# Retention layer with adaLN: order and queues of the first loads, and the second token group's q in halves

### What is the reference?

```python
mod = (silu(c) @ wmod).reshape(B, 6, 1, -1)          # c: (8, 1024)
sa, ca, ga, sb, cb, gb = (mod[:, i] for i in range(6))
h = layernorm(x) * (1 + ca) + sa                     # x: (8, 2048, 1024), f32
q = (h @ W_q.T).reshape(B, T, H, Dh)                 # H = 16, Dh = 64; k and v alike
qk = einsum('bthd,bshd->bhts', q, k)
y = einsum('bhts,bshd->bthd', qk * decay / sqrt(Dh), v)
x = x + ga * (groupnorm(y) @ W_o.T)
h = layernorm(x) * (1 + cb) + sb
x = x + gb * ffn(h)                                  # 64 small units of 16
```

### Which lines change?

The rows x4 to x11 move from SyncE's queue to GpSimd's, which then issues: modulation slices 0 and 1, q weights 0 to 3, x4, x5, q weights 4 to 7, x6 to x11, the iota table, modulation slices 2 and 3, k and v weights. x10 and x11 get buffers of their own (the score tiles `st`, not yet in use). The constants are loaded in pieces: at the start the identities (192 of 704 columns) and the 41 of 425 f32 columns that q needs; the mask and the rest after block 15. The 8 q blocks of group 1 become 16 blocks of 256 columns, tokens of chunks 4 and 5 first (`qa`), then those of 6 and 7 (`qb`), each half scaled on its own (`half`). All later block numbers rise by 8, and the table entries of chunks 4 to 11 and of ScalarE's exponential table are set anew.

```diff
-    seq = [("q", g, h) for g in range(3) for h in range(8)]
+    seq = [("q", 0, h) for h in range(8)]
+    seq += [("qa", 1, h) for h in range(8)] + [("qb", 1, h) for h in range(8)]
+    seq += [("q", 2, h) for h in range(8)]
...
-HTURN_AT = {4: (4,), 5: (5,), 6: (6, 7)}
-HTURN_AT.update({12: (8,), 13: (9,), 14: (10, 11)})
+HTURN_AT = {5: (4,), 6: (5,), 13: (6,), 15: (7,)}
+HTURN_AT.update({19: (8,), 21: (9,), 23: (10, 11)})
...
-AFFINE_AT = {6: (1, 0, 8), 14: (2, 0, 8)}
+AFFINE_AT = {23: (2, 0, 8)}
+HALF_AT = {7: 0, 15: 1}
...
-TABLE_AT = {14 + j: j for j in range(8)}
+TABLE_AT = {24 + j: j for j in range(8)}
...
+            def half(hf):
+                v.wait_ge(S["a_hT"], 6 + 2 * hf)
+                for dc in range(8):
+                    a = hT[1][:, 512 * dc + 256 * hf:512 * dc + 256 * (hf + 1)]
+                    done(v.tensor_scalar_mul(a, a, caT[:, dc:dc + 1]), ("half", hf, dc))
...
         def _(sc):
-            sc.dma_start(kb_sb[:], kb_d[:, :]).then_inc(S["s_kb"], 16)
+            sc.dma_start(kb_sb[:, 512:704], kb_d[:, 512:704]).then_inc(S["s_kb"], 16)
             for c in (2, 3):
                 sc.dma_start(xa[c][:], x_d[128 * c:128 * (c + 1), :]).then_inc(S[f"s_x{c}"], 16)
-            sc.dma_start(kf_sb[:], kf_d[:, :]).then_inc(S["s_kf"], 16)
+            sc.dma_start(kf_sb[:, K_GSC:K_BD], kf_d[:, K_GSC:K_BD]).then_inc(S["s_kf"], 16)
...
             wm_load(0)
             wm_load(1)
-            for j in range(8):
-                g.dma_start(wq[:, 1024 * j:1024 * (j + 1)], wq_d[j, :, :]).then_inc(S[f"s_wq{j}"], 16)
-            g.wait_ge(S["s_xq2"], 32)
+            for j in range(4):
+                wq_load(j)
+            x_load(4)
+            x_load(5)
+            for j in range(4, 8):
+                wq_load(j)
+            for c in range(6, 12):
+                x_load(c)
+            g.dma_start(iota_sb, io_d[:, :]).then_inc(S["s_io"], 16)
             wm_load(2)
             wm_load(3)
...
-            s.wait_ge(S["s_wm1"], 32)
-            for c in range(4, 12):
-                s.wait_ge(S["d_seq"], vm[("hn", c - 4)])
-                if c == 8:
-                    s.dma_start(iota_sb, io_d[:, :]).then_inc(S["s_io"], 16)
-                    s.wait_ge(S["s_wq5"], 16)
-                s.dma_start(xa[c % 4][:], x_d[128 * c:128 * (c + 1), :]).then_inc(
-                    S[f"s_xq{c % 4}"], 16)
-            s.wait_ge(S["t_blk"], 26)
+            s.wait_ge(S["t_blk"], 16)
+            s.dma_start(kf_sb[:, 0:K_GSC], kf_d[:, 0:K_GSC]).then_inc(S["s_late"], 16)
+            s.dma_start(kf_sb[:, K_BD:K_END], kf_d[:, K_BD:K_END]).then_inc(S["s_late"], 16)
+            s.dma_start(kb_sb[:, 0:512], kb_d[:, 0:512]).then_inc(S["s_mask"], 16)
+            s.wait_ge(S["t_blk"], 34)
...
+                if kind in ("qa", "qb"):
+                    hf = 0 if kind == "qa" else 1
+                    for dc in range(8):
+                        if h == 0:
+                            t.wait_ge(S["d_seq"], vm[("half", hf, dc)])
+                        mm = t.matmul(ps[:, 0:256],
+                                      wq[:, 1024 * h + 128 * dc:1024 * h + 128 * (dc + 1)],
+                                      hT[1][:, 512 * dc + 256 * hf:512 * dc + 256 * (hf + 1)],
+                                      start=(dc == 0), stop=(dc == 7))
```

More of the change, by code:

```diff
@@ L14 @@
 NG = 4
-NBLK = 24 * NG
+NBLK = 24 * NG + 8
 GAMMAS = np.array([1.0 - 2.0 ** (-5.0 - i) for i in range(H)], dtype=np.float64)
 SLICES = [1, 0, 2, 4, 3, 5]
-MOD_AT = {4: 35, 5: 38, 6: 43, 7: 45, 8: 50, 9: 53}
+MOD_AT = {4: 43, 5: 46, 6: 51, 7: 53, 8: 58, 9: 61}
 EPS = 1e-5
@@ L67 @@
 MIX_AT = {POS["v", c - c % 4, 0] + 2 * (c % 4) + 2: c for c in range(NCH)}
[L69 to L72, removed]
-HTURN_AT = {4: (4,), 5: (5,), 6: (6, 7)}
-HTURN_AT.update({12: (8,), 13: (9,), 14: (10, 11)})
+LATE_AT = {POS["k", 4, 0] - 1 + 2 * i: 12 + i for i in range(4)}
+NORM_AT = {3: 4, 4: 5, 9: 6, 10: 7, 12: 8, 16: 9, 19: 10, 20: 11}
+NORM_AT.update(LATE_AT)
+ROOT_AT = {3: 4, 4: 5, 9: 6, 10: 7, 17: 8, 18: 9, 21: 10, 22: 11}
+ROOT_AT.update(LATE_AT)
+SCALE_AT = {4: 4, 5: 5, 10: 6, 11: 7, 17: 8, 18: 9, 20: 10, 22: 11}
+SCALE_AT.update({n + 1: c for n, c in LATE_AT.items()})
+HTURN_AT = {5: (4,), 6: (5,), 13: (6,), 15: (7,)}
+HTURN_AT.update({19: (8,), 21: (9,), 23: (10, 11)})
 HTURN_AT.update({POS["k", 4, 0] + 3 + 2 * i: (12 + i,) for i in range(4)})
 KTURN_AT = {POS["k", c, 1] + 1: c for c in range(8)}
-AFFINE_AT = {6: (1, 0, 8), 14: (2, 0, 8)}
+AFFINE_AT = {23: (2, 0, 8)}
+HALF_AT = {7: 0, 15: 1}
 AFFINE_AT.update({POS["k", 4, 0] + 12 + i: (3, 2 * i, 2 * i + 2) for i in range(4)})
-SHIFT_AT = {31: 1, 37: 2}
-TABLE_AT = {14 + j: j for j in range(8)}
-QFIN_AT = {23 + j: (0, j) for j in range(8)}
-QFIN_AT.update({32 + j: (1, j) for j in range(8)})
-QFIN_AT.update({63 + j: (2, j) for j in range(8)})
+SHIFT_AT = {39: 1, 45: 2}
+TABLE_AT = {24 + j: j for j in range(8)}
+QFIN_AT = {31 + j: (0, j) for j in range(8)}
+QFIN_AT.update({40 + j: (1, j) for j in range(8)})
+QFIN_AT.update({71 + j: (2, j) for j in range(8)})
 GN_AT = {POS["v", 4 * g, 0] + 9 + j: (g, j) for g in range(3) for j in range(8)}
-GN_LAST_AT = {91: 12, 93: 13, 94: 14}
-FOLD_AT = {82 + j: j for j in range(8)}
+GN_LAST_AT = {99: 12, 101: 13, 102: 14}
+FOLD_AT = {90 + j: j for j in range(8)}
 def build_nc():
@@ L201, in stage, with xin @@
         return ybf[:, o:o + 4096]
+    def xin(c):
+        return st[c - 10][:].bitcast(F32) if c in (10, 11) else xa[c % 4][:]
     def xr(t):
@@ L246, in build_nc @@
     sem_names = (
-        ["s_small", "s_kb", "s_kf", "s_io", "s_win", "s_wout", "s_wo"]
+        ["s_small", "s_kb", "s_kf", "s_mask", "s_late", "s_io", "s_win", "s_wout", "s_wo"]
         + [f"s_wm{k}" for k in range(12)] + ["s_wm1b"]
@@ L251, in build_nc @@
         + [f"s_x{i}" for i in range(4)]
-        + [f"s_xq{i}" for i in range(4)]
+        + [f"s_xq{i}" for i in range(8)]
         + [f"s_xr{i}" for i in range(12)]
@@ L296, in ln_a @@
                 if 4 <= c < 12:
-                    v.wait_ge(S[f"s_xq{c % 4}"], 16 * (c // 4))
+                    v.wait_ge(S[f"s_xq{c - 4}"], 16)
                 else:
                     v.wait_ge(S[f"s_x{c % 4}"], 16 if c < 4 else 32)
-                ln_stats(c, xa[c % 4])
+                ln_stats(c, xin(c))
             def ln_hn(c):
@@ L305, in ln_hn @@
                     v.wait_ge(S["t_hT"], c - 1)
-                done(v.tensor_scalar(hn[c % 2][:], xa[c % 4][:], rho[:, c:c + 1],
+                done(v.tensor_scalar(hn[c % 2][:], xin(c), rho[:, c:c + 1],
                                      nmr[:, c:c + 1], ALU.mult, ALU.add), ("hn", c))
             def shift(g):
-                v.wait_ge(S["t_blk"], 8 * (g + 1))
+                v.wait_ge(S["t_blk"], {0: 8, 1: 24, 2: 32}[g])
                 for dc in range(8):
@@ L315, in q_finish @@
             def q_finish(g, j):
-                v.wait_ge(S["a_q"], 8 * g + j + 1)
+                v.wait_ge(S["a_q"], {0: 1, 1: 17, 2: 25}[g] + j)
                 a = qf[g][:, 512 * j:512 * (j + 1)]
@@ L404, in _ @@
                 if kind == "k":
+                    if c == 0 and h == 0:
+                        v.wait_ge(S["s_late"], 32)
                     if c >= 4 and h == 0:
@@ L420, in _ @@
                         v.wait_ge(S["t_Y"], c - 1)
+                    if n == POS["v", 0, 0] - 1:
+                        v.wait_ge(S["s_mask"], 16)
                     v.wait_ge(S["t_S"], 2 * c + rnd + 1)
@@ L428, in _ @@
                         mod_out(k)
-                if n == 21:
+                if n == 29:
                     v.wait_ge(S["t_mod"], 4)
@@ L434, in _ @@
                     shift(0)
-                if n == 22:
+                if n == 30:
                     v.wait_ge(S["t_qb"], 1)
@@ L454, in _ @@
                     affine(*AFFINE_AT[n])
+                if n in HALF_AT:
+                    half(HALF_AT[n])
                 if n in GN_AT:
@@ L464, in _ @@
                         gn_stats(j, ch, ch + 1, ch - 9)
-                if n == 89:
+                if n == 97:
                     gn_base()
-                if n == 63:
+                if n == 71:
                     settle()
@@ L593, in q_out @@
                 sc.wait_ge(S["t_blk"], n + 1)
-                sc.activation(qf[g][:, 512 * h:512 * (h + 1)],
-                              ps_a[:, 512 * (n % 2):512 * (n % 2 + 1)], AF.Identity, bias=0.0,
+                lo, hi = {"q": (0, 512), "qa": (0, 256), "qb": (256, 512)}[kind]
+                sc.activation(qf[g][:, 512 * h + lo:512 * h + hi],
+                              ps_a[:, 512 * (n % 2):512 * (n % 2) + hi - lo], AF.Identity,
+                              bias=0.0,
                               scale=kf_sb[:, K_GSC + 4 * h + g:K_GSC + 4 * h + g + 1]
@@ L619, in _ @@
             for n in range(NBLK + 1):
-                if n < 24:
+                if n < 32:
                     if n == 0:
@@ L639, in _ @@
                     turned_k(KTURN_AT[n])
```

(53 more changed lines are left out.)

### Where does the old version spend its time?

The page is one execution under the profiler, slowest core; times in us unless marked ns, Lnnn a source line. Parts: engine busy times, 40 slices in busy tenths (PEclk is TensorE's granted clock), DMA queues, the critical chain, the costliest instruction groups (busy, mean ns, idle before and its releaser), DMA issues.

```text
span 374.5 us, 7795 instructions; the slowest of 8 cores (367.4 to 374.5 us)
## 1 busy us (share of the span) xinstructions
PE 322.0 (86%) x2754; PEld 166.0 (44%) x2754; DVE 255.5 (68%) x544; ACT 157.3 (42%) x248; POOL 67.7 (18%) x116
## 2 busy tenths in 40 slices
PE   0078899799999999999989999999699869999852
PEld 0053445255445555655434455445243435555430
DVE  0584666215688988554887544987699947888785
ACT  1242557651243267534000352035233566777760
POOL 8000069031002213004000200020289100000000
PEclk9999999899999999999999999999999969999895
DMA  7999989999995539404914894360602231599628
GB/s 182 223 176 254 253 193 165 157 169 162 216 207 99 85 58 158 71 4 74 148 22 78 158 208 132 73 236 5 225 3 56 56 58 39 162 279 268 185 111 336
DMA packets 44501, 53.75 MB, mean 144 GB/s; under 512 B 28527, under 2 KB 28783, under 8 KB 44336
## 3 DMA queue, kind: packets, MB, share of 16 engines
q0 software_dynamic: 14416, 27.66, 42.0%
q1 hardware_dynamic: 29472, 24.15, 22.9%
q10 hardware_dynamic: 576, 1.45, 1.5%
HBM read 60.20 MB, written 8.39 MB: 183 GB/s over the span
## 4 chain that ended last, share of the span: by engine, by line
PE 60%; DVE 17%; DMA 9%; issue 6%; ACT 4%; POOL 2%; DVEq 0%; ACTq 0%; POOLq 0%
PE ps_a L922 24%; PE ps_a L911 13%; DMA wq_sb<-wq 9%; PE ps_b L1069 4%; PE ps_a L1069 3%; PE ps_b L944 2%; PE psY L992 2%; DVE st L423 2%; PE psY L983 2%; PE psKV L1083 2%; PE psM L1095 2%; DVE lst L282 1%; DVE qf L542 1%; PE psM L852 1%; DVE xa L551 1%
## 5 line engine op out<-in xcount | busy, mean ns | idle before, releaser
L911 PE MATMUL ps_a<-hT,wq_sb 128*128 128x512 bf16 x256 | 62.7, 397 | 7.1 <-DVE hT L328 3.7
L922 PE MATMUL ps_a<-wv_sb,hT 128*128 128x512 bf16 x256 | 60.8, 380 | 0.0
L922 PE MATMUL ps_a<-wk_sb,hT 128*128 128x512 bf16 x256 | 57.8, 379 | 1.4 <-DVE kt L412 1.4
L423 DVE TENSOR_TENSOR st<-ps_b,kb_sb 128x512 bf16<-128x512 f32 x64 | 41.1, 684 | 25.1 <-PE ps_b L944 25.0
L636 ACT CAST vt<-ps_a 128x512 bf16<-128x512 f32 x32 | 18.8, 586 | 87.0 <-PE ps_a L922 87.0
L911 PEld LDWEIGHTS ps_a<-hT,wq_sb 128*128 128x128 bf16 x256 | 25.0, 101 | 39.2 <-issue 16.6
L740 POOL DMA_DIRECT2D ybf<-wm x40 | 21.6, 563 | 108.5 <-DMA xa<-x 39.8
L922 PEld LDWEIGHTS ps_a<-wk_sb,hT 128*128 128x128 bf16 x256 | 24.3, 98 | 29.8 <-issue 2.3
L922 PEld LDWEIGHTS ps_a<-wv_sb,hT 128*128 128x128 bf16 x256 | 22.6, 98 | 26.1
L412 DVE TENSOR_TENSOR kt<-ps_a,kf_sb 128x512 bf16<-128x512 f32 x32 | 22.0, 687 | 13.6 <-PE ps_a L922 13.2
L1069 PE MATMUL ps_a<-wq_sb,ybf 128*128 128x512 bf16 x128 | 28.9, 379 | 1.6 <-DVE ybf L526 1.6
(11 more groups left out here) (154 smaller groups left out, 446.2 us busy)
## 6 DMA issues: line engine op xcount, KB each, us to landing
ybf<-wm POOLq DMA_DIRECT2D x40, 256.0 KB, 8.9
xa<-x SPq DMA_DIRECT2D x18, 512.0 KB, 8.0
out<-xa SPq DMA_DIRECT2D x8, 512.0 KB, 3.3
wq_sb<-wq POOLq DMA_DIRECT2D x8, 256.0 KB, 30.5
wk_sb<-wk POOLq DMA_DIRECT2D x8, 256.0 KB, 17.3
wv_sb<-wv POOLq DMA_DIRECT2D x8, 256.0 KB, 25.5
wq_sb<-wo POOLq DMA_DIRECT2D x1, 2048.0 KB, 14.6
xa<-x POOLq DMA_DIRECT2D x4, 512.0 KB, 17.3
```

Source lines behind the costliest of these rows:

```text
L423: done(v.tensor_mul(st[c % 2][:, 1024 * gg + 512 * rnd:1024 * gg + 512 * (rnd + 1)], ps_b[:, 512 * gg:512 * (gg + 1)], mask), ("S", c, rnd))
L911: mm = t.matmul(ps, wq[:, 1024 * h + 128 * dc:1024 * h + 128 * (dc + 1)], hT[c % 3][:, 512 * dc:512 * (dc + 1)], start=(dc == 0), stop=(dc ...
L922: mm = t.matmul(ps, hT[c // 4 % 3][:, 512 * dc + 128 * i:512 * dc + 128 * (i + 1)], w[:, 4096 * h + 512 * dc:4096 * h + 512 * (dc + 1)], s ...
```

### How fast was the old version?

| | before |
|---|---|
| time, median of 3 runs | 375.12 us (373.87 to 375.64) |
| profiled execution, core 2, span | 374.5 us |
| spans of the eight cores | 367.4 to 374.5 us |
| TensorE busy | 322.0 us (86%) |
| VectorE / ScalarE / GpSimd busy | 255.5 / 157.3 / 67.7 us |
| first matmul of q | 27.16 us |
| first matmul of k | 87.25 us |
| issue to landing, q weights (GpSimd's queue), median | 30.5 us |
| issue to landing, k weights, shortest and longest (issued at 54.35 us on) | 13.4, 21.3 us |
| issue to landing, v weights, shortest and longest (issued at 59.04 us on) | 21.4, 29.4 us |

### What did the forecast say?

TensorE was taken as pacemaker from first q to first k matmul except where data are late, with DMA engines full. Sum: 1.2 + 2.5 - 0.3 - 0.3 + 1.0 = about 4.1 us, so 371.0 us, range 367.5 to 374.3 us.

### Faster or slower?

Slower: a run takes 1.0% more time than it did.

| | before | after |
|---|---|---|
| time, median of 4 runs | 374.75 us (373.87 to 375.64) | 378.41 us (376.27 to 380.77) |
| ratio to before, 95% interval | | 1.0101 (1.0051 to 1.0151) |
| profiled execution, slowest core, span | 374.5 us (core 2) | 376.0 us (core 5) |
| spans, mean of the eight cores | 370.1 us | 373.1 us |
| first q matmul, mean of the cores | 28.3 us | 28.1 us |

The change made the kernel slower, by 0.5 to 1.5%. The whole loss is there before k begins: the first k matmul comes 2.9 us later on the mean of the cores, and the spans are 3.0 us longer.

The account below looks back on a forecast made before the run.

Parts of the forecast that it names:

- TensorE sets the pace between the first q and the first k matmul, and what is won or lost there reaches the end: Between 27.16 and 87.25 us TensorE is the pacemaker except where data are late; what is won before 87 us should reach the end.
- Constants in pieces: 1.2 us earlier start: At the head of the queues: about 0.3 MB of constants leave, so rows, weights and start of q come about 1.2 us earlier.
- Of the wait for q weights 2.5 us come back: In q: weights no longer share the DMA engines with four x chunks, so 2.5 of the 3.4 us wait come back.
- TensorE is not held by x6 and x7.: In group 1 of q: x4 and x5 are enough for eight half blocks, so x6 and x7 cause no wait; no separate size.
- Two new places without a block between transpose and use: 4.0 us of waits against 3.7 us: Transposes of chunk 7 (n=15) and of 10 and 11 (n=23): waits of about 1.8 and 2.2 us, 4.0 against 3.7 us now.
- Sixteen half blocks in place of eight whole ones cost 0.3 us more: In group 1 of q: sixteen half blocks carry as many columns as eight whole ones, for perhaps 0.3 us more.
- The clock gives 1 us back: After the 2.62 us gap: 32 matmuls took 8.91 us against 7 at full clock; half of that, 1 us, comes back.
- The way to a slower kernel: Queue makes x11 and modulation slices late, longer gaps lower the clock for 20 us: 377.5 us; chance of slower 0.08.

### Why was the prediction wrong?

The prediction said 371.0 us (367.5 to 374.3), faster; the kernel took 378.41 us, 1.0101 of before. The main cause of the measured outcome: the change's tables give VectorE, ScalarE and TensorE the statistics, roots, transposes and scalings of chunks 6 to 11 too late in their in-order programs, so that TensorE stands idle for 6.3 us in five places (2.6 us in one place before) between the first half blocks of group 1 and group 2 of q, although the rows are in their buffers. With only those table entries moved, and every load, block and matmul kept, the kernel took 373.13 us, 0.9915 of before, and the first k matmul came 5.2 us earlier than with the change.

- **TensorE sets the pace between the first q and the first k matmul, and what is won or lost there reaches the end.** Right. Against the kernel before, the first k matmul moved by +2.9 us with the change, +3.6 with the new loads alone, +7.2 with the half blocks and tables alone, -2.4 with the table entries moved and +1.0 with the idle stretches filled, and the times, by their ratios, by +3.8, +2.7, +7.5, -3.2 and +1.2 us.
- **Constants in pieces: 1.2 us earlier start.** Right in sign, too large. The first q matmul came at 28.1 us where it was 28.3 us; over the four kernels with the constants in pieces the mean is 27.8 us, over the two with whole constants 28.3 us, so about 0.5 us, with cores of one execution up to 1.8 us apart.
- **Of the wait for q weights 2.5 us come back.** Right: it went from 3.1 to 0.1 us on the mean of the cores, 0.5 us more than was forecast, and the half blocks begin 4.2 us earlier than group 1 did, counted with the same transposes done.
- **"TensorE is not held by x6 and x7."** Half right. x6 lands near 43 us where it landed at 38 us, as it now follows eight weights in one queue; with the new loads alone, and whole blocks in the old tables, TensorE waited 3.8 to 5.9 us for it, and the kernel took 378.13 us (1.0071). The half blocks give TensorE work in that time, but their own table wastes part of it: VectorE stood 3.2 us before the scaling of the first half with the statistics of x6 behind it.
- **Two new places without a block between transpose and use: 4.0 us of waits against 3.7 us.** This is the step that failed. It forecast 0.3 us more waiting, and the trace has 3.7 us more. The two places were seen, and priced about right (1.6 us where 1.8 us were expected, and 1.7 to 2.1 us for 2.2 us). But the 3.7 us set against them hold 0.95 us ahead of the first q matmul, which the change does not touch (1.31 us there after); what the two places replace is the one wait of 2.6 us ahead of group 2. And three more waits were not seen: for the normalised rows of chunk 8 (0.2 to 0.8 us), chunk 10 (1.5 us) and chunk 11 (0.7 us). They come from the chain statistics, root, scaling, and that chain was never laid beside the new block numbers: only the transposes' places were read from the tables, not those of the statistics and roots. With the loads of before and only the half blocks and tables new, the same waits stood there and the kernel took 383.67 us (1.0199).
- **Sixteen half blocks in place of eight whole ones cost 0.3 us more.** Mis-sized. At full clock the first half block of each half is paced by VectorE's eight scalings, 0.21 us apart, where a half matmul takes 0.11 us: six blocks took 6.0 us where six later ones take 5.25 us, and four took 4.25 us for 3.5 us. That is 1.5 us over the steady rate; the first whole block of the group before lost 0.3 us in the same way (five blocks in 8.96 us at 1.73 us each), so 1.2 us, and 0.2 us in the steady rate: 1.4 us.
- **The clock gives 1 us back.** Wrong in sign. The first four blocks of group 2 took 9.2 us on the mean of the cores, where they took 8.2 us before. The forecast was half of 1.9 us, the time over full clock on one core; but three cores of the kernel before took 7.4 us for these blocks at a granted clock of 1.00, so on the mean of the cores only 0.8 us was there to be won. With the idle stretches filled by matmuls that nobody reads they took 7.64 us on every core, the granted clock was 1.00 on all, and the kernel took 377.13 us (1.0032) in place of 1.0101. The Trainium skill, TensorE: Matmul & The Clock Gate, "What's actually happening", has it that the throttled state is the default and that activity releases it; by that rule matmuls of any use would do, and the run agrees.
- **The way to a slower kernel.** The prediction named a way to be slower: one queue makes x11 and the modulation slices late, the gaps grow and the clock falls. Longer gaps and the clock are what came, but not by late rows. Those for chunks 10 and 11 had landed by about 54 us and were first read at 63.8 us.

The sum as measured, on the mean of the cores: 4.2 us won up to the first half block (0.2 us of it in the start), 6.0 us lost from there to group 2 (3.7 us more waiting by the trace's rows, 1.4 us for the half blocks, and 0.9 us left, about what four more drainings of the pipeline ahead of a wait, some 0.16 us apiece, and a lower clock in the second half on two cores, 1.4 us on each, add up to), 1.0 us lost to the clock in group 2. Net 2.9 us later (4.2 - 6.0 - 1.0 gives -2.8).

What stays open: which of the moved entries brings how much, since they were moved together; whether whole blocks, with the new loads and such tables, would do as well as the half blocks, which was not run; and what the whole gain would be with the 2 us wait before chunk 10's transpose gone as well.

### What carries over to other kernels?

When loads are re-ordered in a kernel whose engines run fixed programs, the arrival of the data is half of the change: for each chunk, write the landing, the statistics, the root, the scaling, the transpose and the copy in one line with the block number at which each stands, and look for an engine that waits for one chunk with another's ready work behind it. Here the same loads and half blocks made the kernel 1.0% slower or 0.85% faster by those numbers alone. A half taken early costs a second start, and it needs a block between the transpose that completes it and the block that uses it, as a whole one does.

### What did the runs show of the hardware?

- In the changed kernel five idle stretches of TensorE of 0.2 to 1.7 us, none longer, lay within 18 us, and then the granted clock from 68 to 78 us was 0.66 to 0.68 on five of eight cores; on the other three, two of which had a stretch of 2.1 us among them, it was 0.83. In the kernel before, with one stretch of 2.6 us, it was 0.83 on five cores and 1.00 on three. With the stretches filled by matmuls that nobody reads it was 1.00 on all eight, and the first k matmul came 1.9 us earlier. How the idle time must lie to bring the clock down was not tried.
- A row of x moved from a second queue into the one that carries the converted weights landed 5 us later (38.0 to near 43 us), with the DMA engines full in both cases (a DMA share of 1.06 and 1.07 from 30 to 40 us).
- The start differs by up to 1.8 us between the cores of one execution (first q matmul at 27.2 to 29.0 us), more than the 1.2 us that the constants in pieces were meant to win.
